# AdaLN block with delta-rule attention and a routed MoE: joined router product, transposed residual, new queue orders

## The chip, the cores and the metric

The kernel runs on all 8 cores of one Trainium2 chip, one batch entry of 1024 tokens and 128 channels a core, with no exchange between them. The metric is the device time of the slowest core in microseconds (us), the median of several runs.

## What is computed

For each batch entry, with `mod = silu(c) @ wmod` giving shifts `sa, sb`, scales `ca, cb` and gates `ga, gb` (a gate keeps its sign and is at least 0.25 in size):

```python
h = layernorm(x) * (1 + ca) + sa
q, k, v = h @ Wq, h @ Wk, h @ Wv ; beta = sigmoid(h @ Wbeta + b_beta)
# per head, over tokens: state = state * beta + k * sum(v);  o = (sum of q over the head) * state
y = h + o @ Wo + b_o                       # z in the kernel
x = x + ga * (ln_g * layernorm(y) + ln_b)
h = layernorm(x) * (1 + cb) + sb           # h2 in the kernel
probs = softmax((layernorm(h) * ln_gamma + ln_beta) @ gate_w.T)   # 8 experts, the top 2 kept
out = sum_e comb[e] * (gelu(h @ w1[e].T) @ w2[e].T)               # hidden width 256
x = x + gb * out
```

The scan over tokens is a plain recurrence per channel, since only the sum of v enters.

## The kernel before

The 1024 tokens are 8 tiles of 128, in three groups: A (2 tiles), B (4), C (2). Each group goes through the same stages, each a small helper that waits on semaphores and counts one up; the order in which an engine runs the helpers of all groups is written out by hand, one list for each engine (SP, GpSimd or POOL, ScalarE or ACT, VectorE or DVE, TensorE or PE). Nothing is planned at run time; an engine works its list strictly in order.

The stages of a group, with the engine and the names of the helpers: `stats`, `moments`, `add_epsilon` (DVE), `rstd` (POOL, L344) and `mean_part` (DVE) or directly `normalize` (DVE or ACT) make a layernorm; its place is "1" (before attention), "z" (behind it) or "2" (before the experts); "3" is the router's own. `turn_n1` transposes to channels by tokens (PE, L1047) and `modulate_h` writes h (ACT). `project_beta/v/k/q` (PE, L1051) are fp32 products of a group's columns. `vsum`, `beta_root`, `beta` (ACT), `key_value` (L643), `scan` (L652), `read_state` (L658, DVE) give o. z is built token-major in PSUM: `z_from_h` (PE, L1138) multiplies h + b_o with the identity, one product a tile, and `z_from_o` (L1144) accumulates o @ Wo on it. `center_z` (L667) and `residual_a` (L677, DVE) give the new x; `residual_a` needs `add_shift` of its group (POOL, L371). `turn_n2` transposes again; ACT writes h2 three times from the same PSUM columns, as fp32 (`modulate_h2`), rounded (`round_h2`) and squared about the mean shift (`square_h2`), and `low_h2` (DVE) takes the difference of the first two.

`route` (PE, L1165 and L1166) makes for each tile a product of h2 with 9 columns (8 centred expert gates and 1/128 for the mean), and a second one of the squares with 1/128. From these DVE has mean, variance (L704) and, behind POOL's `rstd("3", ...)`, the logits; then come sorting, the top two, a softmax built from ACT's tanh (`exp_root`), and `combine`.

`up(g, e, f)` (PE) makes half of an expert's hidden columns in one of 3 PSUM banks, and `gelu` (ACT, L507) empties it. Experts 0 to 3 of group A are whole fp32 products (L1180); all others are three fp32r products of split weights and activations (L1184, L1185, L1187), for which `round_w1` (ACT) and `split_w1` (POOL, L350) must have split w1. `down(g, e)` (PE, L1198) has 2 products a tile into one of 2 banks with weights that `gate_w2` (POOL, L357) scaled; `add_expert` (DVE, L811) adds them with the token's weight, which needs `combine` of the group, and frees the bank. `keep_warm(n)` (L1057) issues n products of a constant bf16 tile that nobody reads. SP loads everything at the start and stores each group when its last expert is added.

## Time and profile before

| | |
|---|---|
| median of 3 runs | 88.01 us (87.94 to 88.22) |
| the profiled execution | 87.79 us, span 85.6 us on its slowest core |
| spans of the 8 cores | 84.6 to 85.6 us |
| PE, DVE, ACT, POOL busy | 80.6, 55.0, 42.9, 26.5 us |
| PE, the 256 records of the down products | 31.4 us |
| DMA, mean over the span | 46 GB/s |

Busy time counts an instruction from its start to its modelled end; matmuls overlap, so the distance between two starts is what one costs in a stream. An fp32 product appears as two records, a transposition or an fp32r product as one. Idle time is put down to what ended last before the instruction started.

### The profile page before, as it was taken

Reading aid. Unit: us, or ns where it says so; the run is one execution under the profiler, and the core shown is the slowest. Engines: PE = TensorE matmul, PEld = TensorE weight load, DVE = VectorE, ACT = ScalarE, POOL = GpSimd, SP = SyncE. Lnnn points to the kernel's source line nnn. Section 1 sums busy time; section 2 is a strip of 40 time slices with the busy share of each in tenths; the row PEclk is TensorE's granted clock in tenths of the full one; section 3 lists DMA queues with packets and bytes.
Section 4 is the critical chain, followed back from the end, with each engine's and each line's share of the span. In section 5 each row is a group of like instructions: output and inputs, shape, how many; then the busy total and the mean of one; then the engine's idle time right before and its main releaser. Section 6 shows DMA issues by size and latency. Waiting matters only on the chain.

```text
span 85.6 us, 1859 instructions; the slowest of 8 cores (84.6 to 85.6 us)
## 1 busy us (share of the span) xinstructions
PE 80.6 (94%) x616; PEld 73.8 (86%) x616; DVE 55.0 (64%) x260; ACT 42.9 (50%) x98; POOL 26.5 (31%) x41
## 2 busy tenths in 40 slices
PE   5999999997999998999999999999999999999960
PEld 5998988545999997999899878999998999999950
DVE  0258497869999498979953686599764327252250
ACT  4315649998607797619324999060007252513600
POOL 4030147699979906107944000300000000000000
PEclk9999999999999999999999999999999999999998
DMA  0998995000000000000010000000000000300001
GB/s 17 200 258 202 311 374 184 4 0 0 0 0 0 11 0 0 0 0 0 0 65 8 0 0 0 0 0 0 8 0 0 0 0 0 122 8 0 4 0 61
DMA packets 1737, 3.93 MB, mean 46 GB/s; under 512 B 320, under 2 KB 960, under 8 KB 1472
## 3 DMA queue, kind: packets, MB, share of 16 engines
q1 hardware_dynamic: 1584, 3.81, 14.8%
q8 instruction: 5, 0.08, 0.3%
q14 instruction: 4, 0.03, 0.1%
q10 hardware_dynamic: 144, 0.01, 0.1%
HBM read 3.29 MB, written 0.52 MB: 45 GB/s over the span
## 4 chain that ended last, share of the span: by engine, by line
PE 81%; POOL 7%; issue 4%; DVE 2%; ACT 2%; DVEq 0%; POOLq 0%
PE down_ps L1198 34%; PE up_ps L1184 8%; PE up_ps L1185 8%; PE up_ps L1187 8%; PE down_ps L1057 7%; PE up_ps L1180 4%; POOL r L344 3%; PE ps L1051 2%; PE ps L1166 2%; PE ps L1138 2%; PE ps L1165 2%; PE ps L1144 2%; PE ps L1047 2%; ACT beta_tanh L468 1%; DVE n_tm L627 1%
## 5 line engine op out<-in xcount | busy, mean ns | idle before, releaser
L507 ACT ACTIVATE hidden_cm<-up_ps 128x256 f32<-128x256 f32 (+1 forms) x48 | 21.2, 458 | 25.6 <-PE up_ps L1187 21.1
L1198 PE MATMUL down_ps<-w_gated,hidden_cm 128*128 128x128 f32 x256 | 31.4, 276 | 0.0
L1198 PEld LDWEIGHTS down_ps<-w_gated,hidden_cm 128*128 128x128 f32 x256 | 30.1, 192 | 0.5 <-issue 0.2
L811 DVE SCALAR_TENSOR_TENSOR x_tm<-down_ps,comb_tm,x_tm 128x128 f32<-128x128 f32 x64 | 18.6, 344 | 13.3 <-PE down_ps L1198 12.9
L1184 PE MATMUL up_ps<-h_hi,w_hi 128*128 128x256 f32 (+1 forms) x40 | 14.6, 366 | 0.0
L344 POOL TENSOR_TENSOR r<-ve,minus_half 128x2 f32<-128x2 f32 (+1 forms) x9 | 7.7, 856 | 21.7 <-DVE ve L619 11.9
L1185 PE MATMUL up_ps<-h_hi,w_lo 128*128 128x256 f32 (+1 forms) x40 | 13.1, 327 | 0.0
L1187 PE MATMUL up_ps<-h_lo,w_hi 128*128 128x256 f32 (+1 forms) x40 | 13.1, 327 | 0.0
L1057 PE MATMUL down_ps<-warm 128*128 128x128 bf16 x96 | 9.2, 262 | 1.1 <-DVE warm L872 1.1
L1057 PEld LDWEIGHTS down_ps<-warm 128*128 128x128 bf16 x96 | 8.3, 124 | 1.9 <-DVE warm L872 1.1
L1187 PEld LDWEIGHTS up_ps<-h_lo,w_hi 128*128 128x128 f32 x40 | 7.5, 188 | 0.7
L1184 PEld LDWEIGHTS up_ps<-h_hi,w_hi 128*128 128x128 f32 x40 | 7.6, 189 | 0.6
L1185 PEld LDWEIGHTS up_ps<-h_hi,w_lo 128*128 128x128 f32 x40 | 7.6, 190 | 0.6
L444 ACT ACTIVATE n_tm<-x_tm,nmr,r 128x128 f32<-128x128 f32 x12 | 5.0, 482 | 4.4 <-DVE nmr L635 4.4
L357 POOL TENSOR_TENSOR w_gated<-w,rows 128x256 f32<-128x256 f32 x8 | 6.7, 866 | 0.0
L350 POOL TENSOR_TENSOR w_lo<-w,w_hi 128x256 fp32r<-128x256 f32 x8 | 6.1, 789 | 0.0
L607 DVE BATCH_NORM_STATS2 bn<-x_tm 128x6 f32<-128x128 f32 x16 | 3.7, 281 | 2.8 <-DMA x_tm<-in_x 2.8
L1051 PE MATMUL ps<-h_cm,made_w 128*128 128x512 f32 (+1 forms) x12 | 4.7, 496 | 0.0
L344 POOL TENSOR_TENSOR r_z<-ve_z,minus_half 128x2 f32<-128x2 f32 (+1 forms) x3 | 2.4, 805 | 6.3 <-DVE ve_z L619 6.2
L1180 PE MATMUL up_ps<-h_cm,w 128*128 128x256 f32 x16 | 4.2, 383 | 0.0
L627 DVE TENSOR_SCALAR n_tm<-x_tm,mv,r 128x128 f32<-128x128 f32 x4 | 2.0, 550 | 1.7 <-POOL r L344 1.7
L1047 PE MATMUL ps<-ident,n_tm 128*128 128x128 f32 x14 | 2.5, 280 | 0.6 <-DVE n_tm L627 0.6
(127 smaller groups left out, 101.8 us busy)
## 6 DMA issues: line engine op xcount, KB each, us to landing
w<-in_w1T SPq DMA_DIRECT2D x1, 1024.0 KB, 8.8
w<-in_w2T SPq DMA_DIRECT2D x1, 1024.0 KB, 11.7
attn_in<-in_attn SPq DMA_DIRECT2D x1, 264.0 KB, 4.0
x_tm<-in_x SPq DMA_DIRECT2D x2, 128.0 KB, 5.8
x_tm<-in_x SPq DMA_DIRECT2D x1, 256.0 KB, 4.2
wmod_sb<-in_wmod SPq DMA_DIRECT2D x1, 256.0 KB, 5.4
out<-x_tm SPq DMA_DIRECT2D x2, 128.0 KB, 1.9
out<-x_tm SPq DMA_DIRECT2D x1, 256.0 KB, 2.4
```

What stands on the lines that cost most here:

```text
L344: nc.gpsimd.tensor_tensor(ln_r[ln][:, g.at_tiles], ln_ve[ln][:, g.at_tiles], minus_half[:, 0:g.tiles], ALU.pow).then_inc(r_done[ln], 1)
L350: nc.gpsimd.tensor_tensor(w1_lo[:, of_e], w1[:, of_e], w1_hi[:, of_e].bitcast(F32), ALU.subtract)\
L357: nc.gpsimd.tensor_tensor(w2_gated[:, e], w2[:, e], rows[:, GATE_B:GATE_B + 1, :].broadcast_to([P, 2, P]), ALU.mult)\
L507: nc.scalar.activation(hidden_of(g, e)[:, f], src, ACT.Gelu).then_inc(gelu_done, 1)
L811: ins = nc.vector.scalar_tensor_tensor(out=x2_tm[:, at], in0=down_ps[:, j % DOWN_BANKS, tile(t)], scalar=comb_tm[:, g.first_tile + t, e:e ...
L1051: return nc.tensor.matmul(dst[:, 0:g.n], weights, h_cm[:, g.tok], start=True, stop=True)
L1057: nc.tensor.matmul(down_ps[:, 0, 0:P], warm[:], warm[:], start=True, stop=True)
L1180: nc.tensor.matmul(dst, w1[:, w], h2_cm[:, g.tok], start=True, stop=True).then_inc(up_done, 1)
L1184: nc.tensor.matmul(dst, w1_hi[:, w], h2_hi[:, g.tok], start=True, stop=False)
L1185: nc.tensor.matmul(dst, w1_lo[:, w], h2_hi[:, g.tok], start=False, stop=False)
L1187: nc.tensor.matmul(dst, w1_hi[:, w], h2_lo[:, g.tok], start=False, stop=True).then_inc(up_done, 1)
L1198: ins = nc.tensor.matmul(down_ps[:, j % DOWN_BANKS, tile(t)], hidden_of(g, e)[:, f, tile(t)], w2_gated[:, e, f, :], start=f == 0, stop=f == 1)
```

## The change

The router: ACT writes the centred h2 (no square) into a tile-wise buffer `routed`, beside 8 gate columns and one of 1/128 for each tile; PE makes one product a tile of the 128 centred columns with all 137, three tiles in one bank and B's fourth in another. The diagonal of its first 128 columns holds the sums of squares; DVE takes them with a product with the identity and a sum (`tensor_tensor_reduce`), one for each tile. `z_from_h` issues its products with the identity in transposing mode, and `z_from_o` goes on accumulating on them. The orders on POOL, ACT, DVE and PE are rewritten, and there are 81 warm products in place of 96. Left out below: the rest of the orders, where groups B and C are finished, and declarations.

```diff
-gate_w = sb("gate_w", [P, E + 1])
-MEAN, MEAN_SQUARE = E, E + 1
-LOGITS = E + 2
-mean_shift = sb("mean_shift", [P, 1])
+ROUTED = P + E + 1
+GATE, MEAN = slice(P, P + E), P + E
+ROUTED_PER_BANK = BANK // ROUTED
...
-square_cm = sb("square_cm", [P, SEQ])
+routed = sb("routed", [P, TILES, ROUTED])
+diagonal = sb("diagonal", [P, TILES, P])
...
+def routes_of(g):
+    fit = min(g.tiles, ROUTED_PER_BANK)
+    parts = [(g.first_tile, ps2[:, 0:fit * ROUTED].rearrange("p (t k) -> p t k", k=ROUTED))]
+    if fit < g.tiles:
+        parts.append((g.first_tile + fit, ps0[:, BANK // 2:BANK // 2 + (g.tiles - fit) * ROUTED]
+                      .rearrange("p (t k) -> p t k", k=ROUTED)))
+    return [(slice(first, first + cols.shape[1]), cols) for first, cols in parts]
...
 rstd("z", A)
 add_shift(A)
 split_w1(4)
+add_shift(B)
 rstd("1", C)
-gate_w2(0)
 rstd("2", A)
-gate_w2(1)
-gate_w2(2)
-gate_w2(3)
-gate_w2(4)
-gate_w2(5)
-gate_w2(6)
-gate_w2(7)
-rstd("3", A)
 split_w1(5)
 split_w1(6)
 split_w1(7)
-rstd("z", B)
-add_shift(B)
-rstd("2", B)
-add_shift(C)
-rstd("z", C)
 split_w1(0)
 split_w1(1)
+gate_w2(0)
 split_w1(2)
 split_w1(3)
+gate_w2(1)
+gate_w2(2)
+rstd("3", A)
+rstd("z", B)
+gate_w2(3)
+gate_w2(4)
+rstd("2", B)
+rstd("z", C)
+gate_w2(5)
+gate_w2(6)
+add_shift(C)
+gate_w2(7)
+rstd("3", B)
 rstd("2", C)
-rstd("3", B)
...
-def square_h2(g):
+def center_h2(g):
     act.wait_ge(n2_turned, nth(g))
     act.wait_ge(gate_done, 1)
-    nc.scalar.activation(square_cm[:, g.tok], ps2[:, 0:g.n], ACT.Square, scale=scales[:, 1:2],
-                         bias=shift_mid[:]).then_inc(square_done, 1)
+    nc.scalar.activation(routed[:, g.at_tiles, 0:P], by_tile(ps2[:, 0:g.n]), ACT.Identity,
+                         scale=scales[:, 1:2], bias=shift_mid[:]).then_inc(routed_done, 1)
...
+modulate_h(A)
 repeat_beta()
-modulate_h(A)
 repeat_heads(0)
...
 round_w1(1)
 round_w1(2)
 round_w1(3)
+beta_root(B)
 vsum(B)
-beta_root(B)
+bias_h(B)
+beta(B)
 normalize("1", C)
-beta(B)
-bias_h(B)
-square_h2(A)
 modulate_h2(A)
+center_h2(A)
 round_h2(A)
 gelu(A, 0, 0)
 gelu(A, 0, 1)
+modulate_h(C)
 gelu(A, 1, 0)
 gelu(A, 1, 1)
 gelu(A, 2, 0)
 gelu(A, 2, 1)
-exp_root(A)
+bias_h(C)
 gelu(A, 3, 0)
-modulate_h(C)
+vsum(C)
 gelu(A, 3, 1)
-bias_h(C)
 gelu(A, 4, 0)
 gelu(A, 4, 1)
-vsum(C)
 gelu(A, 5, 0)
 gelu(A, 5, 1)
 gelu(A, 6, 0)
+exp_root(A)
 gelu(A, 6, 1)
-gelu(A, 7, 0)
 beta_root(C)
-gelu(A, 7, 1)
 beta(C)
 normalize("2", B)
+gelu(A, 7, 0)
+gelu(A, 7, 1)
+modulate_h2(B)
 round_h2(B)
-modulate_h2(B)
-square_h2(B)
+center_h2(B)
...
-def logits_of(g):
-    return ps2[:, 0:g.tiles * LOGITS].rearrange("p (t k) -> p t k", k=LOGITS)
-
 def router_mean(g):
     dve.wait_ge(logits_ps_done, nth(g))
-    nc.vector.tensor_scalar(mean_3[:, g.at_tiles], logits_of(g)[:, :, MEAN], mean_shift[:], None,
-                            ALU.subtract).then_inc(mean_3_done, 1)
+    for tiles, cols in routes_of(g):
+        ins = nc.vector.tensor_copy(mean_3[:, tiles], cols[:, :, MEAN])
+    ins.then_inc(mean_3_done, 1)
 def router_mean_square(g):
     dve.wait_ge(mean_3_done, nth(g))
 def router_variance(g):
     dve.wait_ge(minus_square_3_done, nth(g))
-    nc.vector.tensor_tensor(var_3[:, g.at_tiles], minus_square_3[:, g.at_tiles],
-                            logits_of(g)[:, :, MEAN_SQUARE], ALU.add).then_inc(var_3_done, 1)
+    dve.wait_ge(logits_ps_done, nth(g))
+    dve.wait_ge(consts, 5)
+    for tiles, cols in routes_of(g):
+        for t in range(tiles.start, tiles.stop):
+            ins = nc.vector.tensor_tensor_reduce(
+                diagonal[:, t], cols[:, t - tiles.start, 0:P], ident[:], scale=1.0 / P,
+                scalar=minus_square_3[:, t:t + 1], op0=ALU.mult, op1=ALU.add, accum_out=var_3[:, t:t + 1])
+    ins.then_inc(var_3_done, 1)
 def router_epsilon(g):
     dve.wait_ge(var_3_done, nth(g))
     dve.wait_ge(logits_ps_done, nth(g))
     dve.wait_ge(r_done["3"], nth(g))
-    nc.vector.tensor_tensor(scaled_logits[:, g.at_tiles], logits_of(g)[:, :, 0:E],
-                            over_experts(ln_r["3"], g), ALU.mult).then_inc(logits_scaled, 1)
+    for tiles, cols in routes_of(g):
+        per_token = ln_r["3"][:, tiles].rearrange("p (t o) -> p t o", o=1)
+        ins = nc.vector.tensor_tensor(scaled_logits[:, tiles], cols[:, :, GATE],
+                                      per_token.broadcast_to([P, tiles.stop - tiles.start, E]), ALU.mult)
+    ins.then_inc(logits_scaled, 1)
 def bias_logits(g):
     dve.wait_ge(logits_scaled, nth(g))
...
     dve.wait_ge(consts, 5)
-    nc.vector.tensor_tensor(gate_w[:, 0:E], gate_gamma[:], ps2[:, E:2 * E], ALU.subtract)
-    nc.vector.tensor_copy(gate_w[:, MEAN:], mean_w[:, 0:1])
+    def over_tiles(cols):
+        return cols.rearrange("p (o e) -> p o e", o=1).broadcast_to([P, TILES, E])
+    nc.vector.tensor_tensor(routed[:, :, GATE], over_tiles(gate_gamma[:]), over_tiles(ps2[:, E:2 * E]),
+                            ALU.subtract)
+    nc.vector.tensor_copy(routed[:, :, MEAN], mean_w[:, 0:TILES])
     nc.vector.tensor_copy(gate_bias[:], ps2[:, 2 * E:3 * E])
-    nc.vector.tensor_copy(mean_shift[:], ps2[:, 3 * E:3 * E + 1])
...
 set_warm()
 stats("1", A)
-half_beta_bias()
-fold_gamma()
 silu_gate()
 moments("1", A)
+fold_gamma()
+add_epsilon("1", A)
+half_beta_bias()
 silu()
-add_epsilon("1", A)
 normalize("1", A)
 modulation_a()
...
 stats("1", C)
 center_z(A)
 moments("1", C)
+add_epsilon("1", C)
+residual_a(A)
 center_gate()
-residual_a(A)
-add_epsilon("1", C)
 stats("2", A)
 moments("2", A)
 add_epsilon("2", A)
...
 router_mean(A)
 router_mean_square(A)
 router_variance(A)
+stats("z", B)
+moments("z", B)
+add_epsilon("z", B)
 router_epsilon(A)
-stats("z", B)
+center_z(B)
 scale_logits(A)
-moments("z", B)
 bias_logits(A)
-center_z(B)
+residual_a(B)
 sort_logits(A)
-add_epsilon("z", B)
+stats("2", B)
 below_top(A)
 index_top(A)
+moments("2", B)
+mark_top(A)
+add_epsilon("2", B)
 exp_denominator(A)
-mark_top(A)
 exp_reciprocal(A)
 choose(A)
 exp_base(A)
-residual_a(B)
+mean_part("2", B)
+key_value(C)
 exp_square(A, 0)
-stats("2", B)
+scan(C)
 exp_square(A, 1)
-moments("2", B)
+read_state(C)
 sum_exps(A)
 choose_exps(A)
-add_epsilon("2", B)
 invert_sum(A)
 combine(A)
 add_expert(A, 0)
+stats("z", C)
 add_expert(A, 1)
-key_value(C)
-mean_part("2", B)
-scan(C)
+moments("z", C)
+add_epsilon("z", C)
 add_expert(A, 2)
-read_state(C)
+low_h2(B)
 add_expert(A, 3)
 add_expert(A, 4)
-stats("z", C)
-moments("z", C)
-add_epsilon("z", C)
 center_z(C)
+router_mean(B)
+router_mean_square(B)
+router_variance(B)
 add_expert(A, 5)
-low_h2(B)
+router_epsilon(B)
+residual_a(C)
 add_expert(A, 6)
-residual_a(C)
-add_expert(A, 7)
 stats("2", C)
...
     for t in range(g.tiles):
         nc.tensor.matmul(z_bank(g)[:, tile(t)], hb_cm[:, tile(g.first_tile + t)], ident[:],
-                         start=t == 0, stop=False)
+                         start=t == 0, stop=False, is_transpose=True)
...
-    pe.wait_ge(square_done, nth(g))
-    for t in range(g.tiles):
-        at = tile(g.first_tile + t)
-        cols = ps2[:, t * LOGITS:(t + 1) * LOGITS]
-        nc.tensor.matmul(cols[:, 0:E + 1], h2_cm[:, at], gate_w[:], start=True, stop=True)
-        ins = nc.tensor.matmul(cols[:, MEAN_SQUARE:MEAN_SQUARE + 1], square_cm[:, at], mean_w[:, 0:1],
-                               start=True, stop=True)
+    pe.wait_ge(routed_done, nth(g))
+    for tiles, cols in routes_of(g):
+        for t in range(tiles.start, tiles.stop):
+            ins = nc.tensor.matmul(cols[:, t - tiles.start], routed[:, t, 0:P], routed[:, t],
+                                   start=True, stop=True)
     ins.then_inc(logits_ps_done, 1)
...
 modulation_a()
-keep_warm(8)
+keep_warm(3)
 turn_n1(A)
-keep_warm(12)
+keep_warm(10)
+project_k(A)
 project_beta(A)
 project_v(A)
-project_k(A)
 project_q(A)
 modulation_b()
 z_from_h(A)
-keep_warm(8)
+keep_warm(5)
 z_from_o(A)
 keep_warm(4)
 modulation_rows()
 keep_warm(4)
 turn_n1(B)
 gate_weights()
-keep_warm(8)
+keep_warm(4)
+project_beta(B)
 project_v(B)
-project_beta(B)
+keep_warm(4)
+project_k(B)
+project_q(B)
+turn_n2(A)
 keep_warm(3)
-project_q(B)
-project_k(B)
-keep_warm(1)
-turn_n2(A)
-keep_warm(4)
 z_from_h(B)
 up(A, 0, 0)
 up(A, 0, 1)
 route(A)
 z_from_o(B)
-down(A, 0)
+turn_n1(C)
 up(A, 1, 0)
 up(A, 1, 1)
 up(A, 2, 0)
 up(A, 2, 1)
-down(A, 1)
 up(A, 3, 0)
-turn_n1(C)
+project_v(C)
 up(A, 3, 1)
 up(A, 4, 0)
 up(A, 4, 1)
-project_v(C)
 up(A, 5, 0)
 up(A, 5, 1)
 up(A, 6, 0)
+project_q(C)
 up(A, 6, 1)
+project_beta(C)
+down(A, 0)
+project_k(C)
+down(A, 1)
 up(A, 7, 0)
-project_q(C)
-project_beta(C)
 up(A, 7, 1)
-project_k(C)
+z_from_h(C)
+z_from_o(C)
+turn_n2(B)
 down(A, 2)
 down(A, 3)
-z_from_h(C)
 down(A, 4)
-z_from_o(C)
-turn_n2(B)
+route(B)
+up(B, 0, 0)
 down(A, 5)
 down(A, 6)
+up(B, 0, 1)
 down(A, 7)
-up(B, 0, 0)
-up(B, 0, 1)
-route(B)
+up(B, 1, 0)
 down(B, 0)
-up(B, 1, 0)
 up(B, 1, 1)
-turn_n2(C)
 up(B, 2, 0)
 up(B, 2, 1)
+down(B, 1)
+down(B, 2)
+turn_n2(C)
 up(B, 3, 0)
 up(B, 3, 1)
 up(B, 4, 0)
 up(B, 4, 1)
 up(B, 5, 0)
+up(B, 5, 1)
 route(C)
-down(B, 1)
-up(B, 5, 1)
 up(B, 6, 0)
-down(B, 2)
...
```

## Rows read from the trace of the kernel before

**Rows 1.** The page's table by engine: busy us, share of the span, instructions of each engine.

```profile
PE 80.6 (94%) x616; PEld 73.8 (86%) x616; DVE 55.0 (64%) x260; ACT 42.9 (50%) x98; POOL 26.5 (31%) x41
```

**Rows 2.** Busy time of each engine by windows: window, length, busy us (instructions), granted clock, DMA.

```profile
14.00:20.00 6.00, 5.45 (x31) 2.88 (x28) 4.79 (x21) 5.89 (x12) 5.19 (x9) 1.00 0.03 10
...
54.00:70.00 16.00, 16.00 (x129) 15.34 (x128) 9.65 (x47) 4.69 (x10) 0.70 (x1) 1.00 0.00 1
```

**Rows 3.** The chain of waits, TensorE's products: start us, us, engine, tile, line, count.

```profile
7.33 0.67 PE down_ps L1057 x12
...
23.51 1.00 PE ps L1144 x8
...
25.40 1.73 PE up_ps L1180 x8
27.13 0.89 PE down_ps L1198 x8
...
28.46 0.22 PE ps L1047 x2
...
29.34 0.12 PE up_ps L1187
...
36.11 0.45 PE ps L1138 x4
...
42.65 0.12 PE ps L1165 x2
...
44.33 1.89 PE down_ps L1198 x16
```

**Rows 4.** The chain of waits, around the wait at 33 us.

```profile
33.04 0.48 ACT beta_tanh L468
33.52 0.14 issue
```

**Rows 5.** DVE in order of time, 16 to 24 us: start, us, line, operation, shapes.

```profile
16.93 0.75 DVE L619 TENSOR_SCALAR ve<-mv 128x2 f32<-128x2 f32 x1
...
18.50 1.43 DVE L627 TENSOR_SCALAR n_tm<-x_tm,mv,r 128x128 f32<-128x128 f32 x2 [0.75 <-POOL r L344]
...
20.62 1.67 DVE L652 TENSOR_TENSOR_SCAN state_cm<-beta_cm,state_cm,kv_cm 128x512 f32<-128x512 f32 x1
22.33 0.69 DVE L658 TENSOR_TENSOR o_cm<-ps,state_cm 128x512 f32<-128x512 f32 x1
```

**Rows 6.** POOL in order of time, 14 to 24 us.

```profile
14.81 0.73 POOL L350 TENSOR_TENSOR w_lo<-w,w_hi 128x256 fp32r<-128x256 f32 x1
...
16.93 0.73 POOL L357 TENSOR_TENSOR w_gated<-w,rows 128x256 f32<-128x256 f32 x1
...
18.43 5.94 POOL L357 TENSOR_TENSOR w_gated<-w,rows 128x256 f32<-128x256 f32 x7
```

**Rows 7.** DVE in order of time, 24 to 36 us.

```profile
24.42 0.16 DVE L704 TENSOR_TENSOR var<-minus_square,ps 128x2 f32<-128x2 f32 x1
...
26.24 1.14 DVE L667 SCALAR_TENSOR_TENSOR ps<-ps,mv_z,rows 128x128 f32<-128x128 f32 x4
...
30.13 1.13 DVE L677 SCALAR_TENSOR_TENSOR x_tm<-ps,r_z,xb_tm 128x128 f32<-128x128 f32 x4 [1.38 <-POOL xb_tm L371]
...
31.29 0.87 DVE L607 BATCH_NORM_STATS2 bn<-x_tm 128x6 f32<-128x128 f32 x4
...
34.93 0.75 DVE L652 TENSOR_TENSOR_SCAN state_cm<-beta_cm,state_cm,kv_cm 128x256 f32<-128x256 f32 x1
```

**Rows 8.** POOL in order of time, 24 to 30 us.

```profile
25.53 2.10 POOL L350 TENSOR_TENSOR w_lo<-w,w_hi 128x256 fp32r<-128x256 f32 x3
27.74 1.01 POOL L344 TENSOR_TENSOR r_z<-ve_z,minus_half 128x4 f32<-128x4 f32 x1
28.71 1.28 POOL L371 TENSOR_TENSOR xb_tm<-x_tm,rows 128x512 f32<-128x512 f32 x1
```

**Rows 9.** ACT in order of time, 34 us.

```profile
34.95 1.65 ACT L444 ACTIVATE n_tm<-x_tm,nmr,r 128x128 f32<-128x128 f32 x4 [0.77 <-DVE nmr L635]
```

More of the change, by code:

```diff
@@ L247, in adaln_moe_kernel @@
         n2_turned = sem("n2_turned")
-        square_done = sem("square_done")
+        routed_done = sem("routed_done")
         h2_hi_done = sem("h2_hi_done")
@@ L549, in _ @@
             gelu(A, 6, 0)
+            exp_root(A)
             gelu(A, 6, 1)
-            gelu(A, 7, 0)
             beta_root(C)
-            gelu(A, 7, 1)
             beta(C)
             normalize("2", B)
+            gelu(A, 7, 0)
+            gelu(A, 7, 1)
+            modulate_h2(B)
             round_h2(B)
-            modulate_h2(B)
-            square_h2(B)
+            center_h2(B)
             gelu(B, 0, 0)
             gelu(B, 0, 1)
+            gelu(B, 1, 0)
             normalize("2", C)
-            gelu(B, 1, 0)
+            exp_root(B)
             gelu(B, 1, 1)
-            round_h2(C)
             gelu(B, 2, 0)
-            exp_root(B)
             gelu(B, 2, 1)
             modulate_h2(C)
+            center_h2(C)
             gelu(B, 3, 0)
             gelu(B, 3, 1)
-            square_h2(C)
             gelu(B, 4, 0)
             gelu(B, 4, 1)
+            round_h2(C)
             gelu(B, 5, 0)
@@ L576, in _ @@
             gelu(B, 6, 0)
-            exp_root(C)
             gelu(B, 6, 1)
@@ L580, in _ @@
             gelu(B, 7, 1)
+            exp_root(C)
             gelu(C, 0, 0)
@@ L962, in _ @@
             add_expert(A, 0)
+            stats("z", C)
             add_expert(A, 1)
-            key_value(C)
-            mean_part("2", B)
-            scan(C)
+            moments("z", C)
+            add_epsilon("z", C)
             add_expert(A, 2)
-            read_state(C)
+            low_h2(B)
             add_expert(A, 3)
             add_expert(A, 4)
-            stats("z", C)
-            moments("z", C)
-            add_epsilon("z", C)
             center_z(C)
+            router_mean(B)
+            router_mean_square(B)
+            router_variance(B)
             add_expert(A, 5)
-            low_h2(B)
+            router_epsilon(B)
+            residual_a(C)
             add_expert(A, 6)
-            residual_a(C)
-            add_expert(A, 7)
             stats("2", C)
+            scale_logits(B)
             moments("2", C)
             add_epsilon("2", C)
-            router_mean(B)
-            router_mean_square(B)
+            bias_logits(B)
+            add_expert(A, 7)
+            sort_logits(B)
             mean_part("2", C)
-            router_variance(B)
-            router_epsilon(B)
-            scale_logits(B)
-            bias_logits(B)
-            sort_logits(B)
+            index_top(B)
             below_top(B)
-            index_top(B)
             mark_top(B)
@@ L998, in _ @@
             exp_square(B, 0)
-            low_h2(C)
             exp_square(B, 1)
@@ L1005, in _ @@
             add_expert(B, 0)
+            add_expert(B, 1)
+            add_expert(B, 2)
+            low_h2(C)
             router_mean(C)
@@ L1010, in _ @@
             scale_logits(C)
-            add_expert(B, 1)
             bias_logits(C)
             sort_logits(C)
+            below_top(C)
             index_top(C)
-            below_top(C)
             mark_top(C)
-            choose(C)
             exp_denominator(C)
@@ L1021, in _ @@
             exp_square(C, 0)
-            add_expert(B, 2)
+            add_expert(B, 3)
             exp_square(C, 1)
-            choose_exps(C)
             sum_exps(C)
             invert_sum(C)
+            add_expert(B, 4)
+            choose(C)
+            choose_exps(C)
             combine(C)
-            add_expert(B, 3)
-            add_expert(B, 4)
             add_expert(B, 5)
@@ L1278, in _ @@
             up(B, 5, 0)
+            up(B, 5, 1)
             route(C)
-            down(B, 1)
-            up(B, 5, 1)
             up(B, 6, 0)
-            down(B, 2)
+            up(B, 6, 1)
+            up(B, 7, 0)
+            up(B, 7, 1)
             down(B, 3)
@@ L1286, in _ @@
             down(B, 5)
-            up(B, 6, 1)
-            up(B, 7, 0)
-            up(B, 7, 1)
             down(B, 6)
+            down(B, 7)
             up(C, 0, 0)
@@ L1294, in _ @@
             up(C, 1, 1)
-            down(B, 7)
             down(C, 0)
@@ L1298, in _ @@
             up(C, 2, 1)
-            down(C, 1)
             up(C, 3, 0)
             up(C, 3, 1)
-            up(C, 4, 0)
+            down(C, 1)
             down(C, 2)
             down(C, 3)
+            up(C, 4, 0)
             up(C, 4, 1)
@@ L1307, in _ @@
             up(C, 5, 1)
-            down(C, 4)
-            down(C, 5)
             up(C, 6, 0)
@@ L1313, in _ @@
             up(C, 7, 1)
+            down(C, 4)
+            down(C, 5)
             down(C, 6)
```

## The prediction

> **What bounds the kernel now.** I read the table by engine first: TensorE (PE) is busy for 80.6 us of a span of 85.6 [rows 1]. The table of windows then says where: a stretch of 6 us before 20 us has 5.45 us of PE work, and the stretch from 54 to 70 has 16.00 of 16.00 [rows 2]. So from about 20 us on there is one queue without a hole, and what shortens it shortens the kernel, unless something else becomes late. Before that, PE is filled with warm products and does not decide. I took prices from the chain of waits: it runs over PE nearly without a break, so the distance between two starts is the real cost, where the duration of one instruction also holds its pipeline [rows 3]. An fp32 product is two records: 0.89 us for 8 records of 128 columns is 0.111 us each, 1.73 us for 8 of 256 columns is 0.216. A transposition is one record of 0.11 us, a fp32r step of an up product 0.12, a warm product 0.67/12 = 0.056. The one real wait in the dense part is at 33.04: 0.48 + 0.14 us for beta_root(C) [rows 4]. The queues of VectorE (DVE), GpSimd (POOL) and ScalarE (ACT) I read in order of time, because the change moves nearly everything in them.
>
> **Part 1, the router.** Before, a tile takes two fp32 products, one of 9 and one of 1 column: for the four tiles of B from 42.65 to 44.33, 0.42 us a tile. Four loaded halves at about 0.11 bound it, not the columns. After, it is one product of 137 columns: two records, each 0.111 + 9/128 x (0.216 - 0.111) = 0.119, so 0.24 us a tile. PE saves 0.18 a tile: A 0.36, B 0.72, C 0.36, together 1.44 us [rows 3]. ACT's square becomes a shift from the same PSUM columns, of the same size: nothing. DVE pays: the variance, one small operation of 0.16, becomes one tensor_tensor_reduce of 128x128 for each tile. No row shows that operation. The nearest by operands (PSUM and SBUF in, 128x128) are center_z, 4 in 1.14 us, and residual_a, 4 in 1.13 [rows 7]: 0.28 each is the lower bound. The upper is two such passes, 0.57, if product and sum do not go together. I take 0.30: A +0.45 us, B +1.05, C +0.45, with one more small copy and scaling for B's fourth tile, which lies in another bank.
>
> **Part 2, z in transposing mode.** The residual part of z for C costs 0.45 us for two tiles. As a transposition it is one record a tile, 0.11 (turn_n2 of two tiles: 0.22), so half: 0.22 less for C, 0.44 for B, 0.22 for A [rows 3]. Accumulating on it costs nothing that I can see, since the second product is unchanged; its bounds are 0 and 0.11 a tile, the saving lost. Beside this, the Trainium skill (TensorE: Matmul & The Clock Gate, Terms) calls transpose mode 4x faster for FP32; that would be 0.056 a tile and 0.3 us more off B and C. The row shows a factor of two and no more, so I go by 0.11. A's part lies before 20 us, where PE waits for others.
>
> **Part 3, the head.** Fifteen warm products fewer are 0.84 us of PE. The path to turn_n2(A) at 20 us is not PE's, though, but DVE and POOL. POOL finishes r_z, xb(A) and the split of w1 at 15.54; now add_shift(B) (1.28) stands in front of rstd("1", C): 16.82, then 0.70, 17.52 [rows 6, 8]. On DVE add_epsilon("1", C) moves to 14.9, into the split of w1 (from 14.81, 0.73). Such a two-element operation that takes 0.16 elsewhere took 0.75 at 16.93, and ended with POOL's w2 gating that started at 16.93 [rows 5, 6]; so it ends at 15.55. Residual_a (two tiles, 0.57) to 16.1; center_gate, one SBUF copy of which can again wait for add_shift(B), to 16.9; stats, moments, epsilon about 0.9, to 17.8; rstd("2", A) to 18.5. Before, n2(A) starts at 18.50. The gain here is nothing. The Trainium skill (SBUF — State Buffer, SBUF: two separate sides) has the shared port pair as an exclusive lock for the whole instruction; by that the two waits are as above, and the trace agrees with 0.75 against 0.16.
>
> **Part 4, from 20 us.** Key_value(B) starts at 19.9 to 20.0, the scan at 20.62, o_cm(B) at 22.33 and done at 23.02 [rows 5]. These do not move. PE's way to z_from_o(B), which starts at 23.51 now, gets shorter: z_from_h(B) -0.44, route(A) -0.36, warm products -0.1; it is there at 22.6 and waits for o_cm until 23.1. So 0.9 us saved gives 0.4; it ends at 24.05.
> Then to z_from_o(C) PE has: turn_n1(C) 0.22, six whole ups at 0.43, 2.6, four projections at 0.43, 1.7, eight split ups at 3 x 0.12, 2.9, down(A, 0) and (A, 1) 1.8, z_from_h(C) 0.22: 9.45 us, so it is there at 33.5. The wait of 0.62 for beta_root(C) is hidden now, because down(A, 0) stands between project_beta(C) and project_k(C) [rows 3, 4].
> What is late next is DVE's chain to o_cm(C). POOL: from 18.5 ten slabs (five splits, gate 0, two splits, gates 1 and 2) stand ahead of rstd("3", A). Seven gates beside the same DVE work took 5.94, 0.85 each; three splits later took 2.10, 0.70. Six at 0.85 and four at 0.70 are 7.9: 26.4, rstd("3", A) 0.70, rstd("z", B) 1.01: 28.2 [rows 6, 8]. DVE has z(B) centred by 27.6, so residual_a(B) starts at 28.2. It starts at 30.13 now, held up by add_shift(B), which has been moved ahead. From there: residual 1.13, stats 0.87, sorting, indices, moments and marks of some 1.1, rstd("2", B) 1.0, mean_part, key_value(C), scan(C) 0.75, two squares, read_state(C), together 2.1: 34.4 [rows 7, 8]. PE waits 0.8 to 0.9 us for it. z_from_o(C) and turn_n2(B) take 0.9, to 35.2 (ACT's normalize("2", B), 1.65 from 32.6, is done at 34.3 [rows 9]). down(A, 2) writes the bank that add_expert(A, 0) must free; that now comes after read_state(C), at about 34.8 + 0.6, and add_expert(A, 1) after stats("z", C): 0.35 us of wait in two places. Three downs (2.7): route(B) starts at 38.25. It needs 0.96, up(B, 0, 0) and (0, 1) 1.4, down(A, 5) to (A, 7) 2.7: 43.3. The kernel before has all of that done at 44.33 [rows 3]: 1.0 us gained.
> After that the weights of B are the question: down(B, 2) needs add_expert(B, 0). With means at 39.4, variance by 41.0, rstd 1.0, exp_root(B) behind ACT's normalize("2", C) at 46.2 and 2 us of small work, comb(B) is there at 48.4 and the first add done at 49.5; PE wants it at 49.75. That just fits. C's route gives a further 0.3. The end, last down to last store, is as before.
>
> **Sum:** 1.0 + 0.3 = 1.3 us less. The profiled execution took 87.79 us (span 85.6, so 2.2 around it) and the median of the runs is 88.01, 0.2 above. 88.0 - 1.3 = 86.7 us. About 0.3%, 0.26 us, is what a measurement of this kernel can tell from no change.
>
> **Rivals.** (a) The DVE and POOL chain is shorter than I add up and PE does not wait. Then all PE work that goes comes out: router 1.44, z of B and C 0.66, the wait 0.62, warm products 0.1, less 0.1 of start: 2.7 us, 85.3. For it: my slabs and small operations each carry 0.1 to be cut. Against: o_cm(B) at 23.02 is not moved by anything. Chance 0.25.
> (b) The diagonal reduction costs 0.57, its upper bound. A's adds 0.55 to the chain before z(B) is centred, POOL at 0.85 for all slabs adds as much, and B's adds 1.1, so that down(B, 2) waits some 0.85 us. It decides from about 0.35 each. 1.3 - 0.8 - 0.85 = -0.35: 88.3. Chance 0.10, half of it within 0.3%.
> (c) Slower by the clock: the granted clock is 1.00 (2.4 GHz) in the windows, though 0.55 of the 6 us from 14 to 20 are without PE work. Now PE stands from about 10.8 (end of five warm products) to 11.5, where o_cm(A) comes, with transpositions in front of that. If the level fell to 1.2 GHz there, the four products of B's q, k, v and beta (0.88 us each, two records of 512 columns, eight of 256 take 1.73) would take 3.5 us more, of which some 0.9 is slack before key_value(B): +2.6 - 1.3, 89.3. The Trainium skill (TensorE: Matmul & The Clock Gate, Part 4: PE-mode transpose) says that transpositions do not count as busy for the clock. Against it: turn_n1(B)'s four transpositions at its start and those 0.55 us leave 1.00 in the window 14 to 20 [rows 2]. It decides if the clock is below 1 before 17 us. Chance 0.06.
> (d) The flag does not change what is executed: z keeps two records. B's and C's z lie just ahead of a wait, so the time is 86.7 all the same; 0.04.
> The forecast with its near kin (0.7 to 1.9 us gained) has 0.50; 0.05 is left for other waits.
>
> **Numbers.** 86.7 us. The range takes in (a) with 0.2 below it, and down to almost no gain for a dear reduction: 85.1 to 87.9. Faster: forecast, (a), (d) and a little of the rest, 0.82; same 0.07, slower 0.11.
>
> **What will show it.** Route as 16 records of about 0.119 spacing and no second product; z's residual part as 8 records; tensor_tensor_reduce at 0.28 to 0.33; PE waiting before z_from_o(B) (about 0.4) and before z_from_o(C) (about 0.8), both for o_cm; no wait at beta_root(C); clock 1.00 through the head. Wrong if there is no wait at the second place (then (a)), if DVE's reduction is above 0.35, or if down(B, 2) waits.

## The result, and the profile after

The kernel with the change takes 87.03 us in the median of 16 executions (86.61 to 88.17), the kernel before, timed beside it, 88.00. The ratio is 0.989, with an interval of 0.986 to 0.991: about 1.0 us less, where the forecast was 1.3. In single executions of some kernels below (one of E6, two of E7, one of E9) the four cores of one die show a mean clock of 0.82 to 0.93, and the time is 94.6 to 96.5 us; ratios leave these out.

The profiled execution took 88.17 us, and on its slowest core the clock was low for a few microseconds, so I read core 2 here and come back to core 1 at the end. First the spans and the mean granted clock of the cores, after:

```profile
core 1: 86.0 us, clock 0.980
core 2: 84.6 us, clock 1.000
```

The page of after, its table by engine (core 1). PE has 39 records fewer than in [rows 1], DVE 14 more:

```profile
PE 79.4 (92%) x577; PEld 71.3 (83%) x577; DVE 57.3 (67%) x274; ACT 43.2 (50%) x98; POOL 26.2 (30%) x41
```

Groups of instructions by line, shapes kept apart, core 2 of after: busy us and mean ns of one, then idle time in front.

```profile
L1183 PE MATMUL ps<-routed 128*128 128x137 f32 x16 | 2.5, 290 | 0.0
L716 DVE CUSTOM_DVE_ANT_0 diagonal<-ps,ident,minus_square 128x128 f32<-128x128 f32 x8 | 2.4, 348 | 0.1
...
L1157 PE MATMUL ps<-ident,hb_cm 128*128 128x128 f32 x6 | 1.0, 277 | 0.1
L716 DVE DVE_READ_ACCUMULATOR2_ANT var<- 128x1 f32 x8 | 0.7, 83 | 0.0
```

The route is 16 records for 8 tiles and nothing beside them, and z's residual part is 6 records here and 2 more into up_ps: both as the diff says. The reduction appears as two instructions a tile. PE in order of time, core 2 of after (the last bracket is the idle time and what ended it):

```profile
20.19 0.44 PE L1066 MATMUL ps<-ident,n_tm 128*128 128x128 f32 x2 [0.64 <-DVE n_tm L637]
...
22.39 0.71 PE L1183 MATMUL ps<-routed 128*128 128x137 f32 x4
23.28 1.16 PE L1163 MATMUL ps<-attn_in,o_cm 128*128 128x128 f32 x8 [0.19 <-DVE o_cm L668]
...
31.74 0.67 PE L1070 MATMUL ps<-h_cm,attn_in 128*128 128x256 f32 x2
...
33.85 0.38 PE L1157 MATMUL ps<-ident,hb_cm 128*128 128x128 f32 x2
34.48 0.71 PE L1163 MATMUL ps<-attn_in,o_cm 128*128 128x128 f32 x4 [0.24 <-DVE o_cm L668]
35.02 0.60 PE L1066 MATMUL ps<-ident,n_tm 128*128 128x128 f32 x4
35.72 3.01 PE L1215 MATMUL down_ps<-w_gated,hidden_cm 128*128 128x128 f32 x24
38.56 1.10 PE L1183 MATMUL ps<-routed 128*128 128x137 f32 x8
```

The forecast had these marks at 23.1 (z_from_o(B)), 34.4 (z_from_o(C)) and 38.25 (route(B)). The idle times in brackets are counted from the end of the record before, which runs on beyond the point at which the next product could start; between starts, as the forecast counts, PE stands about 0.35 us at z_from_o(B) and 0.4 at z_from_o(C) (33.85 and two records of 0.11 make 34.07). DVE in order of time, core 2 of after, the head and then the reduction:

```profile
16.20 0.68 DVE L905 COPY routed<-mean_w 128x8 f32<-128x8 f32 x1
...
17.72 0.17 DVE L629 TENSOR_SCALAR ve<-mv 128x2 f32<-128x2 f32 x1
...
18.71 1.42 DVE L637 TENSOR_SCALAR n_tm<-x_tm,mv,r 128x128 f32<-128x128 f32 x2 [0.75 <-POOL r L354]
...
24.63 0.35 DVE L716 CUSTOM_DVE_ANT_0 diagonal<-ps,ident,minus_square 128x128 f32<-128x128 f32 x1
24.90 0.08 DVE L716 DVE_READ_ACCUMULATOR2_ANT var<- 128x1 f32 x1
24.90 0.35 DVE L716 CUSTOM_DVE_ANT_0 diagonal<-ps,ident,minus_square 128x128 f32<-128x128 f32 x1
...
28.60 1.13 DVE L687 SCALAR_TENSOR_TENSOR x_tm<-ps,r_z,xb_tm 128x128 f32<-128x128 f32 x4 [0.53 <-POOL r_z L354]
```

Two starts of the reduction are 0.27 us apart, the 0.35 overlap. Residual_a(B) starts at 28.60 instead of 30.13 [rows 7], and the chain of waits of core 2 of after runs just there, through POOL's slabs, rstd and DVE, before it comes back to PE and stays:

```profile
27.49 1.02 POOL r_z L354
28.60 1.13 DVE x_tm L687 x4
29.87 0.77 DVE bn L617 x4
...
34.03 0.40 DVE o_cm L668
34.48 0.71 PE ps L1163 x4
...
38.72 0.94 PE ps L1183 x8
...
56.31 0.67 PE ps L1183 x4
```

To compare kernels without the DMA's scatter at the start, I count from the start of center_z(A), the first step of z's normalization for A (about 14 us), and take the median of the eight cores of each profiled execution, in us:

| start of | before | after | difference |
|---|---|---|---|
| turn_n2(A) | 5.90 | 6.03 | +0.13 |
| z_from_o(B) | 9.29 | 9.12 | -0.17 |
| z_from_o(C) | 23.20 | 20.31 | -2.89 |
| A's products, up(B, 0), route(B) all done | 30.11 | 29.34 | -0.77 |
| last weight load of the down products ends | 68.38 | 67.46 | -0.92 |

Z_from_o(C) is earlier mostly because down products now follow it. The fourth row is the comparison of 44.33 with 43.3 in the prediction: 1.0 was forecast, 0.77 came. Behind it 0.3 was forecast and 0.15 came.

### The profile page after: what moved, and what is told of

The parts are those of the page before. It is cut to its first block, busy times and chain, and to the rows that moved or that the text cites. A ratio compares the mean times of both kernels' runs of the same rounds, so it can differ in the third digit from the quotient of the medians.

```text
span 86.0 us, 1798 instructions; the slowest of 8 cores (84.2 to 86.0 us)
## 1 busy us (share of the span) xinstructions
PE 79.4 (92%) x577; PEld 71.3 (83%) x577; DVE 57.3 (67%) x274; ACT 43.2 (50%) x98; POOL 26.2 (30%) x41
## 4 chain that ended last, share of the span: by engine, by line
PE 58%; POOL 16%; DMA 8%; DVE 8%; issue 4%; SPq 1%; ACT 1%; DVEq 0%; POOLq 0%
PE down_ps L1215 32%; DMA x_tm<-in_x 8%; POOL w_lo L360 8%; PE up_ps L1201 7%; PE up_ps L1204 7%; PE up_ps L1202 6%; POOL w_gated L367 2%; POOL r L354 2%; POOL xb_tm L381 2%; DVE bn L617 2%; PE ps L1183 2%; PE ps L1100 2%; DVE x_tm L687 1%; PE up_ps L1163 1%; POOL r_z L354 1%
## 5 line engine op out<-in xcount | busy, mean ns | idle before, releaser
L1215 PE MATMUL down_ps<-w_gated,hidden_cm 128*128 128x128 f32 x256 | 30.8, 277 | 0.1
L1076 PE MATMUL down_ps<-warm 128*128 128x128 bf16 x81 | 8.5, 276 | 1.1 <-DVE warm L889 1.1
L1076 PEld LDWEIGHTS down_ps<-warm 128*128 128x128 bf16 x81 | 7.7, 132 | 1.8 <-DVE warm L889 1.1
L360 POOL TENSOR_TENSOR w_lo<-w,w_hi 128x256 fp32r<-128x256 f32 x8 | 6.7, 864 | 0.0
L367 POOL TENSOR_TENSOR w_gated<-w,rows 128x256 f32<-128x256 f32 x8 | 6.0, 767 | 0.0
L490 ACT ACTIVATE h_cm<-ps,mods,scales 128x256 f32<-128x256 f32 (+1 forms) x3 | 1.9, 636 | 4.4 <-PE ps L1066 4.4
L695 DVE TENSOR_TENSOR h_lo<-h_cm,h_hi 128x256 fp32r<-128x256 f32 (+1 forms) x3 | 2.0, 651 | 2.9 <-ACT h_hi L497 2.9
```

The lines of the kernel that those rows point to most:

```text
L360: nc.gpsimd.tensor_tensor(w1_lo[:, of_e], w1[:, of_e], w1_hi[:, of_e].bitcast(F32), ALU.subtract)\
L367: nc.gpsimd.tensor_tensor(w2_gated[:, e], w2[:, e], rows[:, GATE_B:GATE_B + 1, :].broadcast_to([P, 2, P]), ALU.mult)\
L1076: nc.tensor.matmul(down_ps[:, 0, 0:P], warm[:], warm[:], start=True, stop=True)
L1215: ins = nc.tensor.matmul(down_ps[:, j % DOWN_BANKS, tile(t)], hidden_of(g, e)[:, f, tile(t)], w2_gated[:, e, f, :], start=f == 0, stop=f == 1)
```

## Experiments

The main theory, P in the expectations, is the prediction's: each part takes its work off PE, and DVE's way to o_cm decides what of it stays. Its rivals are that the gain is in the queue orders, the parts being worth little; and that the parts, DVE's reductions above all, cost elsewhere what they save on PE. Each expectation gives its own numbers. Every kernel was timed in five rounds beside the kernel before; ratios are to that. "Last down" is the mark of the table above (68.38 before, 67.46 after).

**E1, the z part alone**, in the kernel before.

```diff
-                                     start=t == 0, stop=False)
+                                     start=t == 0, stop=False, is_transpose=True)
```

> The kernel before with only z's residual part in transposing mode. Theory P (what PE no longer issues comes out of the time, up to the next arrival of o_cm): z_from_h(B) 0.44 us and z_from_h(C) 0.22 us less, and PE has 0.49 us of room between o_cm(B) (23.02) and z_from_o(B) (23.51), so about 0.6 us faster, 0.993 of before. Theory O (the new orders carry the gain, the parts are hidden): below 0.2 us. If the flag does nothing: no change, and z_from_h keeps 16 records.

Ratio 1.000 (0.997 to 1.003), last down 68.32: a miss; the part alone is worth nothing. The records are halved (z_from_h(B) takes 0.63 where it took 1.13), but then PE stands. Z_from_o(B) starts 9.28 after center_z(A), against 9.29 before. PE in order of time, core 2 of E1:

```profile
20.68 0.63 PE L1138 MATMUL ps<-ident,hb_cm 128*128 128x128 f32 x4
21.63 1.10 PE L1180 MATMUL up_ps<-h_cm,w 128*128 128x256 f32 x4 [0.32 <-ACT h_cm L480]
```

The first up product waits for ACT's modulate_h2(A), which in the old order stands behind square_h2(A). In the change modulate_h2(A) goes first, and this wait is absent above.

**E2, the router alone**, in the old queue orders.

```diff
-            square_h2(A)
+            center_h2(A)
...
-                    nc.tensor.matmul(cols[:, 0:E + 1], h2_cm[:, at], gate_w[:], start=True, stop=True)
-                    ins = nc.tensor.matmul(cols[:, MEAN_SQUARE:MEAN_SQUARE + 1], square_cm[:, at], mean_w[:, 0:1],
+                        ins = nc.tensor.matmul(cols[:, t - tiles.start], routed[:, t, 0:P], routed[:, t],
```

> The kernel before, its orders kept, with only the joined router product. Theory P: route(A) and route(C) 0.11 us each (0.78 to 0.67 as traced after), route(B) 0.74 (1.68 to 0.94): about 0.95 us faster, 0.989. Theory D (the diagonal reductions on DVE, 0.28 to 0.35 us each, delay the weights and so the down products): 0.3 us faster or less, with a wait of PE in front of down(A, 0) or down(B, 2). Theory O: no change.

Ratio 1.001 (0.999 to 1.003), last down 68.44: P missed. Route(B) does take 0.94 us instead of 1.70, and PE waits in new places. PE in order of time, core 2 of E2:

```profile
34.44 2.02 PE L1215 MATMUL down_ps<-w_gated,hidden_cm 128*128 128x128 f32 x16 [0.20 <-issue]
...
47.84 0.41 PE L1066 MATMUL ps<-ident,n_tm 128*128 128x128 f32 x2 [0.51 <-issue]
```

The first is down(A, 2) behind DVE's weights of A, which the reductions delay; with it and a few shorter delays z_from_o(C) starts 23.75 after center_z(A), 0.55 later than before. The second is turn_n2(C): it writes the bank that B's logits and variances are read from, and the four reductions of B now stand ahead of the last reader.

**E3, router and z, old orders.**

> The kernel before with both parts, but with its own orders on every engine. Theory P: the two gains add except that z_from_o(B) can't start before o_cm(B), so 0.4 at B's z, then 0.22 + 0.74 + 0.11: about 1.45 us faster than before, 0.9835, and so 0.4 us faster than the whole change (0.9885). Theory O: the new orders are needed for the gain, so this one is slower than the whole change, 0.993 or above.

Ratio 1.000 (0.999 to 1.002), last down 68.43: P missed by 1.4 us. Counted as in the table, A's products are done at 29.88 against 30.11, so 0.2 is gained by then, and lost again by the end. PE in order of time, core 2 of E3, shows the same second wait:

```profile
47.72 0.41 PE L1066 MATMUL ps<-ident,n_tm 128*128 128x128 f32 x2 [0.49 <-issue]
```

**E4, the new orders alone**: two products a tile, no transposing mode, the old center_gate.

```diff
-            gate_w2(7)
-            rstd("3", A)
+            add_shift(B)
...
-            square_h2(A)
             modulate_h2(A)
+            square_h2(A)
```

> The new orders with the two router products and the full product for z. Theory P: PE has 0.55 us more before z_from_o(B), which starts at about 23.65, then 0.4 later at z_from_o(C), 0.74 in route(B) and 0.11 in route(C): 1.2 us slower than the whole change, 0.2 to 0.3 us slower than before, 1.003. Theory O: most of the gain of 1.0 us stays, 0.991 or below.

Ratio 1.000 (0.997 to 1.002), last down 68.25. So the rival that the gain is in the orders falls too. The head does gain: n2(A) starts 4.07 after center_z(A), against 4.41 before and 4.54 after. A's products are done at 29.69, 0.42 earlier than before, and behind that mark the new orders lose 0.29 again. Neither half of the change is worth anything alone; together they are worth 1.0 us.

**E5, the change without its z part.**

```diff
-                                     start=t == 0, stop=False, is_transpose=True)
+                                     start=t == 0, stop=False)
```

> The whole change, but z's residual part as a full product, as before. Theory W (its PE time is spent in front of a wait anyway): z_from_o(B) starts 0.25 us later, since PE waits only 0.2 us for o_cm(B) there, and z_from_o(C) at most 0.1 later; 0.1 to 0.3 us slower than the whole change, 0.990 to 0.992 of before. Theory P (each PE time counts): 0.66 us slower, 0.996.

Ratio 0.992 (0.989 to 0.995), in the expected range, but its interval meets that of after, and the step named for it did not come: z_from_o(B) is no later. Last down is 67.45, after 67.46, and z_from_o(B) starts 9.11 after center_z(A), after 9.12. PE's waits, core 2 of after and then of E5 (us in total, times, longest):

```profile
PE up_ps L1163 <- DVE o_cm L668: 0.5, 1, 0.5
PE ps L1163 <- DVE o_cm L668: 0.4, 2, 0.2
```

```profile
PE up_ps L1163 <- DVE o_cm L668: 0.2, 1, 0.2
```

With twice the records PE is hardly early any more: the idle times of 0.19 and 0.24 at z_from_o(B) and (C) are gone, and the one for A shrinks from 0.5 to 0.2. The expectation took the 0.19 for all the room at B; between starts it was about 0.35. The z part buys only waiting.

**E6, the mean column written once by a memset**, ahead of everything, instead of by a copy in center_gate.

```diff
                 nc.vector.memset(warm[:], 1.0).then_inc(warm_set, 1)
+                nc.vector.memset(routed[:, :, MEAN], 1.0 / P)
...
-                nc.vector.tensor_copy(routed[:, :, MEAN], mean_w[:, 0:TILES])
```

> The whole change, but the column of 1/128 in routed is written by a memset on DVE at the very start and not by the copy of 0.68 us in center_gate. Theory H (that copy waits for POOL's add_shift(B) and pushes n2(A), o_cm(B) and everything behind): normalize of n2(A) starts 0.45 us earlier after center_z(A) (4.54 us now, 4.07 with the orders alone), and all of it reaches the end: 0.9835. Rival: POOL's queue (rstd of 2, A behind rstd of 1, C) sets that start, and it gains 0.1 us or less, 0.988.

Ratio 0.985 (0.981 to 0.988), 86.60 us: 0.4 us below after, as expected, and every mark moves by about that. Turn_n2(A) 5.54 after center_z(A) (6.03 after), z_from_o(B) 8.64 (9.12), A's products done at 28.85 (29.34), last down 66.97. DVE in order of time, core 2 of E6:

```profile
15.96 0.20 DVE L904 TENSOR_TENSOR routed<-gate_gamma,ps 128x64 f32<-128x64 f32 x1
16.09 0.15 DVE L906 COPY gate_bias<-ps 128x8 f32<-128x8 f32 x1
...
18.11 1.43 DVE L637 TENSOR_SCALAR n_tm<-x_tm,mv,r 128x128 f32<-128x128 f32 x2 [0.52 <-POOL r L354]
```

The copy of 0.68 is gone and nothing comes in its place. E6 has the head of E4 (n2(A) at 4.06 and 4.07) and the same orders, so the two differ by the new operations alone: z_from_o(C) starts at 19.84 and 19.82, and the last down is 1.28 earlier in E6. PE's list has this at the two routes, 0.86 at route(B) and 0.43 at route(C).

**E7, turn_n2(C) later** in the order of E3, to take its wait away, and **E9, ACT's round_h2(C) later too**.

```diff
-            turn_n2(C)
             up(B, 2, 0)
             up(B, 2, 1)
+            turn_n2(C)
```

```diff
-            round_h2(C)
             gelu(B, 2, 0)
...
             gelu(B, 2, 1)
+            round_h2(C)
```

> Both parts in the orders of before (1.0004 of before), with one more edit: PE's turn_n2(C) stands behind up(B, 2, 1) instead of ahead of up(B, 2, 0). Theory V (in the old order route's gain goes into the wait of turn_n2(C) for logits_scaled of B, which the diagonal reductions delay; 0.5 us idle in front of it): that wait goes and 0.5 us come out, 0.994 to 0.995. Rival (the gain is lost elsewhere): 0.999 to 1.001, the wait shows up in front of another instruction.

> As the run with turn_n2(C) moved (1.0037 of before), and on ACT round_h2(C) stands behind gelu(B, 2, 1) too. Theory V (the wait before turn_n2(C) is 0.5 us of lost gain; in the last run ACT, queued behind round_h2(C), held gelu(B, 2, 0) and with it up(B, 3, 0) back by 0.4 us): both waits go, 0.5 us faster than both parts in the old orders, 0.995. Rival (route's gain can't be had in the old orders at all): 0.999 or above.

E7: ratio 1.004 (1.001 to 1.006), a miss. ACT now waits for turn_n2(C) at round_h2(C), with a gelu behind it. PE's waits, core 2 of E7:

```profile
PE up_ps L1201 <- ACT hidden_cm L517: 0.4, 1, 0.4
```

E9: ratio 0.994 (0.992 to 0.997), last down 67.92 against 68.43 in E3. So half a microsecond of the router's gain was in that one bank conflict, in two steps on two engines. The rest of what after has over E9 (67.46) is in A's part: its products are done at 29.34 in after and at 29.88 in E3, whose order E9 shares up to there.

**E8, every reduction issued twice**, the first into spare tiles.

```diff
+                        nc.vector.tensor_tensor_reduce(
+                            spare[:, t], cols[:, t - tiles.start, 0:P], ident[:], scale=1.0 / P,
+                            scalar=minus_square_3[:, t:t + 1], op0=ALU.mult, op1=ALU.add, accum_out=spare_sum[:, t:t + 1])
```

> The whole change, with every diagonal reduction issued twice (the first into a spare tile that nobody reads), 8 more at 0.27 us. Theory C (DVE's chain to o_cm(C) and to the weights of B sets the time): z_from_o(C) 0.55 us later and a wait of up to 0.8 us in front of down(B, 2), together 0.8 to 1.3 us slower than the whole change, 0.998 to 1.004. Theory S (DVE has slack, PE sets the time): 0.2 us or less, 0.991 or below.

Ratio 1.013 (1.010 to 1.016): 2.1 us slower than after, and above the range of 0.8 to 1.3 that was expected. From z_from_o(B) to z_from_o(C) it takes 11.73 us instead of 11.19: A's two more passes cost 0.53, their full time. Then PE in order of time, core 2 of E8:

```profile
43.68 1.13 PE L1220 MATMUL down_ps<-w_gated,hidden_cm 128*128 128x128 f32 x8 [0.83 <-issue]
```

That is down(A, 7), in front of a bank that add_expert(A, 5) frees; add_expert(A, 5) stands behind router_variance(B) in DVE's queue. A's products are done 1.6 us later than in after (30.95 for 29.34), and on the cores at full clock the last down is 1.8 later in the median. The six passes more of A and B cost 1.62 on DVE (6 x 0.27), and PE pays all of it by that mark. The 0.3 between 1.8 and 2.1 is not explained here; two of its six executions have a core at 0.98 or less. So in the changed kernel DVE's time in both places counts in full, and the dear reduction of rival (b) would have hit down(A, 7), not down(B, 2).

**E10, a shorter way to o_cm(C)**, on top of E6: z(B) is normalized ahead of A's variance, residual_a(B) and its statistics ahead of A's logits and sort, POOL's rstd("z", B) ahead of rstd("3", A). **E12, ACT's exp_root(A) behind beta(C)** as well.

```diff
-            rstd("3", A)
             rstd("z", B)
+            rstd("3", A)
...
-            router_variance(A)
...
             add_epsilon("z", B)
+            router_variance(A)
...
+            residual_a(B)
             scale_logits(A)
             bias_logits(A)
-            residual_a(B)
```

```diff
-            exp_root(A)
             gelu(A, 6, 1)
             beta_root(C)
             beta(C)
+            exp_root(A)
```

> The version with the memset (0.9846 of before), and the statistics of z(B) ahead of A's diagonal reductions on DVE, rstd of z(B) ahead of A's router rstd on POOL, residual_a(B) and stats of 2, B ahead of A's logits. Theory C (what is late behind o_cm(B) is this chain): o_cm(C) comes 0.5 us or more earlier, PE's wait before z_from_o(C) and the 0.1 before down(A, 2) go, and PE's other work bounds it: 0.3 to 0.4 us faster than with the memset alone, 0.981. Rival (the weights of A become late instead, a new wait before down(A, 2) or down(A, 3)): 0.984 or above.

> The rebalanced version (0.9843 of before), with one edit on ACT: exp_root(A) stands behind beta(C) and no longer ahead of gelu(A, 6, 1). Theory A (in the rebalanced version ACT idles 1.07 us for below_top(A), so that beta_root(C) and with it project_k(C) come late, 0.39 us of wait on PE, and key_value(C) waits for it): that wait goes, z_from_o(C) comes 0.4 us earlier and all of it reaches the end, 0.980. Rival (the weights of A, now 0.2 us later, hold down(A, 2) back by as much): 0.983 or above.

E10: ratio 0.984 (0.980 to 0.989) where 0.981 was expected, no better than E6. Residual_a(B) is indeed earlier; then ACT is late. DVE, ACT and PE in order of time, core 2 of E10:

```profile
27.45 1.13 DVE L687 SCALAR_TENSOR_TENSOR x_tm<-ps,r_z,xb_tm 128x128 f32<-128x128 f32 x4
```

```profile
30.51 0.21 ACT L509 ACTIVATE exp_tanh<-below 128x16 f32<-128x16 f32 x1 [1.07 <-DVE below L750]
```

```profile
31.51 0.67 PE L1070 MATMUL ps<-h_cm,attn_in 128*128 128x256 f32 x2 [0.39 <-ACT beta_tanh L478]
```

ACT stands 1.07 us at exp_root(A) for the sorted logits of A, with beta_root(C) behind it, and PE waits for that one. E12 removes this wait, and cores 4 to 7 end 66.7 to 66.9 us after center_z(A), against 67.0 in E6 and E10: 0.1 to 0.2 us gained. But the ratio is 0.993 (0.991 to 0.996) where 0.980 was expected; cores 0 to 3 ran below the full clock in all 14 executions. More on that below.

**E11, fewer warm products in the head**: keep_warm(3), (10) and (5) are left out of the changed kernel.

```diff
-            keep_warm(3)
             turn_n1(A)
-            keep_warm(10)
...
-            keep_warm(5)
```

> The whole change without its 3, 10 and 5 warm products before turn_n1(A), behind it and before z_from_o(A). Theory K (the granted clock falls in the head where PE stands too often, as on core 1 of the profiled execution after the change, 0.56 between 12 and 14 us): most cores show a granted clock of 0.99 or less, and the time is 1.0 to 1.5 us longer than the whole change, 1.000 to 1.006. Rival (these products do nothing there): the clock stays at 1.00 on nearly all cores and the time at 0.988 or below.

Ratio 0.999 (0.995 to 1.003), just under the expected 1.000 to 1.006: it gives back the whole gain. The page of E11 (core 0), the row of the granted clock, and the window from 8 to 10 us (length, then PE, PEld, DVE, ACT and POOL busy, clock):

```profile
PEclk9996597599999999999999999999999999999998
```

```profile
8.00:10.00 2.00, 2.00 (x6) 1.53 (x6) 0.52 (x5) 0.77 (x3) 0.00 (x0) 0.50 0.92 242
```

PE had stood 0.72 and 0.75 us before it, for n_tm and h_cm, and here it runs at 0.50 of the clock, its 1.2 GHz. In all 12 executions some core had a mean clock of 0.985 or less, 42 of 96 cores in sum, fewer than the "most" of the expectation; of after it is 3 cores of 128.

## Why the prediction was right, and where it was not

**Right, with its size.** The route's price for B: 0.94 us for four tiles, 0.235 each, with 0.24 forecast [rows 3]. The reduction: 0.27 between starts, 0.30 taken; E8 shows that this is also what it costs PE. Z's residual part, one record a tile. From z_from_o(B) to z_from_o(C): 11.2 us, with 11.3 forecast (23.1 to 34.4), through the links named there; the start of residual_a(B), 28.6 for 28.2. From z_from_o(C) to route(B) 4.1 for 3.85, and from there until A's products are done 4.94 for 5.05. The weights of B fit: PE's list has no wait at down(B, 2). The bank of down(A, 2) holds PE up for some 0.25 us between starts (35.35, the last transposition, to 35.72, where 0.11 is usual), where 0.35 was forecast in two places.

**The head, called "nothing", cost 0.13 us.** The prediction let center_gate wait for add_shift(B) until 16.9 and put n2(A) at 18.5. The copy of eight elements did end at 16.88, with POOL's instruction that started at 15.58 and took 1.28, but n2(A) starts at 18.71. "These do not move" was then wrong by as much: key_value(B) stands behind n2(A) on DVE, and from the start of n2(A) to that of z_from_o(B) it takes 4.57 us (18.71 to 23.28), as the prediction had it (18.5 to 23.1). E6 shows what the copy costs: without it 0.49 comes back at turn_n2(A), and as much at the end. The Trainium skill (SBUF — State Buffer, SBUF: two separate sides) has the pair of ports that DVE and GpSimd share as a lock for the whole instruction; the trace agrees for the copy of 8 elements, which ended with POOL's instruction. It is not so for every DVE operation: the copy of one element in E4 took 0.14 (15.51 to 15.65) in the middle of the same POOL instruction (14.94, 1.27 long).

**A slip of reading, 0.14 us.** At z_from_o(B) the gain was 0.17 and not 0.4. Besides the head, the 0.4 itself was too large: 23.51 was read from the chain of waits [rows 3], which starts such a group later than the order of time does (38.72 against 38.56 for route(B) in the two views above), and 23.1 was a start in order of time. Counted in one view it was 0.27. Head and slip together are the 0.26 missing at the fourth mark (1.03 less 0.77). PE in order of time, core 0 of before:

```profile
23.37 1.14 PE L1144 MATMUL ps<-attn_in,o_cm 128*128 128x128 f32 x8
```

**The new order behind the fourth mark was put at nothing, and costs 0.29: 0.15 was gained there, where the sum had 0.3.** The 0.18 a tile leaves out where the product stands. In the chains of core 2, in front of a down product, route(C) takes 0.79 with the old two products (before) and 0.47 with the new one (E3). Between two up products in fp32r it takes 0.97 with the old ones (E4) and 0.67 with the new one (after). So the saving is some 0.3 in either place, as forecast, and the new place takes 0.2 of it back. The whole stretch agrees: from the fourth mark to the last down it takes 38.27 before, 38.56 in E4 and 38.12 after. The chain of waits, core 2 of E3 and then of E4:

```profile
52.95 0.47 PE ps L1183 x4
```

```profile
56.03 0.30 PE ps L1165 x2
...
57.00 0.34 PE up_ps L1184
```

**The z part, 0.44 for B and 0.22 for C in the account of PE, is worth nothing at either place** (E1, E5), and the prediction had half of this: it let PE wait for o_cm at both, and in rival (d) called the time the same without the flag. Between starts the wait at z_from_o(B) was about 0.35, with 0.4 forecast; at z_from_o(C) it was 0.4 with 0.8 forecast, since PE arrived at 34.07 and not at 33.5, by the later start of z_from_o(B) and by the wait of the next paragraph. One more part of the z account: where a normal product follows the transposition, it is dearer. In E1 z_from_h(C) takes 0.34 instead of 0.45, and the down product behind it 0.97 instead of 0.89.

**The wait for beta_root(C)**, "hidden now", shrank from 0.6 to 0.3: down(A, 0) starts at 30.54 and has 8 steps of 0.11, and project_k(C) starts at 31.74. The prediction did not see that exp_root(A) had been put ahead of beta_root(C) on ACT. It cost nothing, since DVE decides at z_from_o(C); E10, where DVE is earlier, runs into it.

**What the prediction did not ask** is what each half does alone. It priced the orders as moves around the new operations, which was the right question for the sum, and they are worth nothing without them (E4), as the operations are without the orders (E3). The gain is the pair. The operations free 1.28 us of PE in the new orders (E6 against E4). In the old orders DVE's reductions hold up the banks of down(A, 2) and turn_n2(C), and ACT's modulate_h2(A) comes late; the new orders take most of this away (E9 shows it for turn_n2(C) alone, the other two are read from PE's waits). They leave DVE no slack: E8 pays for each further reduction.

**Rivals.** (a) falls: PE waits at z_from_o(C), and E8 shows 1:1 what DVE's time is worth. (b) falls by the 0.27. (c) did not come as the state of the kernel, but its mechanism is real: in 3 of 16 executions one core had a mean clock of 0.985 or less, in the profiled one by a fall in the head, and E11 brings it about on many. (d) does not hold: 8 records.

**A version better than both** is E6, at 86.60 us (E10 is level with it).

## What to carry to other kernels

A removed product is worth its time only up to the next thing that its engine waits for; read that wait before counting, and ask which other queue now carries the work. When an engine takes over work, look for every bank or buffer that it frees behind that work, since one more reader in front of the release can return the whole gain. Constants for a tile are written at the start, not by a small copy in a stretch where GpSimd is dense.
